# Projections and values in the banks of the shifted scores, three pairs of the next batch's scores at the head of a turn

**Profile.** The page is one execution under the profiler, slowest core; times in us unless marked ns, Lnnn a source line. Parts: engine busy times, 40 slices in busy tenths (PEclk is TensorE's granted clock), DMA queues, the critical chain, the costliest instruction groups (busy, mean ns, idle before and its releaser), DMA issues.

```text
span 1380.0 us, 18608 instructions
## 1 busy us (share of the span) xinstructions
PE 1132.5 (82%) x6488; PEld 744.8 (54%) x6488; DVE 624.2 (45%) x2243; ACT 410.7 (30%) x557; POOL 271.2 (20%) x215
## 2 busy tenths in 40 slices
PE   3798998669999998689899888888875059999992
PEld 2355655424676667556666665455543026667771
DVE  4578777460111012366666667876785100001014
ACT  2243453213111210234333444444532012221210
POOL 5333341000000000311221222223301621111111
PEclk9799999879999999789999999999996569999996
DMA  6744322190112253645542223432222412323415
GB/s 180 159 114 114 98 70 71 46 241 31 61 61 94 89 170 59 156 118 127 128 118 79 70 70 91 105 84 70 72 70 65 152 48 81 110 96 99 140 45 198
DMA packets 99289, 139.78 MB, mean 101 GB/s; under 512 B 15980, under 2 KB 81526, under 8 KB 99204
## 3 DMA queue, kind: packets, MB, share of 16 engines
q1 hardware_dynamic: 96132, 131.46, 34.5%
q0 software_dynamic: 3072, 7.22, 1.5%
HBM read 101.33 MB, written 37.92 MB: 101 GB/s over the span
## 4 chain that ended last, share of the span: by engine, by line
PE 64%; DVE 16%; issue 8%; DMA 5%; ACT 3%; POOL 3%; SPq 1%; DVEq 0%; POOLq 0%; ACTq 0%
PE PTT L1589 16%; PE PS L1600 8%; PE PS L1365 6%; PE PO L1424 5%; DVE JUNK L1067 4%; PE PM L1600 4%; PE PO L1600 4%; PE PTT L1409 4%; PE PM L1444 3%; PE PS L1388 3%; DVE MX L1062 3%; PE PTT L1559 2%; POOL expert_inputs L696 2%; PE PTT L1407 2%; ACT XINT L760 2%
## 5 line engine op out<-in xcount | busy, mean ns | idle before, releaser
L760 ACT ACTIVATE XINT<-PTT 128x1024 f32<-128x1024 f32 x160 | 160.9, 1024 | 114.1 <-PE PTT L1409 65.4
L1388 PE MATMUL PS<-STK 96*128 96x256 bf16 x768 | 142.8, 286 | 57.3 <-DVE MX L1067 26.9
L624 POOL TENSOR_TENSOR RSTD<-VE,POWH 128x2 f32<-128x2 f32 x48 | 34.3, 715 | 639.5 <-DVE VE L902 639.1
L1409 PE MATMUL PTT<-STK 99*128 99x256 bf16 (+1 forms) x768 | 137.3, 276 | 15.2 <-ACT XINT L760 11.6
L1388 PEld LDWEIGHTS PS<-STK 96*128 96x128 bf16 x768 | 56.8, 99 | 140.7 <-DVE MX L1067 57.1
L1067 DVE CUSTOM_DVE_ANT_0 JUNK<-PS,XINT 128x256 bf16<-128x256 f32 x256 | 95.4, 418 | 55.0 <-PE PS L1388 54.6
L1589 PE MATMUL PTT<-YALL,WREG 128*128 128x512 f32 x256 | 114.3, 603 | 2.4 <-issue 2.2
L1600 PE MATMUL PS<-WREG,STK 128*128 128x256 f32 x512 | 113.1, 379 | 0.0
L1589 PE MATMUL PTT<-XINT,WREG 128*128 128x512 f32 (+1 forms) x256 | 111.1, 592 | 0.8 <-issue 0.8
L1067 DVE CUSTOM_DVE_ANT_0 JUNK<-PS,YALL 128x256 bf16<-128x256 f32 x256 | 94.1, 418 | 31.4 <-issue 23.1
L1600 PEld LDWEIGHTS PS<-WREG,STK 128*128 128x128 f32 x512 | 97.3, 190 | 19.1 <-issue 6.7
(11 more groups left out here) (166 smaller groups left out, 1650.9 us busy)
## 6 DMA issues: line engine op xcount, KB each, us to landing
WREG<-in_w SPq DMA_DIRECT2D x32, 1024.0 KB, 5.9
query_key_parts<-QKP SPq DMA_DIRECT2D x24, 768.0 KB, 3.7
STK<-query_key_parts SPq DMA_DIRECT2D x96, 192.0 KB, 3.8
STK<-query_key_parts SPq DMA_DIRECT2D x96, 128.0 KB, 3.7
STK<-query_key_parts SPq DMA_DIRECT2D x96, 64.0 KB, 3.9
expert_inputs<-ZERO SPq DMA_DIRECT2D x1, 4112.0 KB, 22.3
YALL<-expert_inputs SPq DMA_DIRECT2D x8, 514.0 KB, 3.8
WREG<-in_ctxT SPq DMA_DIRECT2D x16, 256.0 KB, 3.4
```

The lines of the kernel that those rows point to most:

```text
L760: nc.scalar.activation(PT[lc][pr % 4].rearrange("p h a t -> p (h a t)"), PTT[pr % 2][:, :, :].rearrange("p h k -> p (h k)"), ACT.Exp).then ...
L1388: ins = mm(bk[:, h * T:(h + 1) * T], QS[q.par][0:KSTK, 2 * hp + h, a * P:(a + 1) * P], KS[q.par][0:KSTK, 2 * hp + h, :], start=True, stop= ...
L1409: ins = mm(bk[:, a, :], KS[t.par][0:rows, 2 * pr + h, a * P:(a + 1) * P], QS[t.par][0:rows, 2 * pr + h, :], start=(lc == 2 or (lc == 1 and ...
```

**Timings so far.**

- median of 3 runs: 1380.18 us (1379.15 to 1380.62)
- the profiled execution, its own time and its span: 1382.15 us, span 1380.0 us
- busy, share of the span: TensorE 82%, VectorE 45%, ScalarE 30%, GpSimd 20%
- TensorE busy in 35 to 200 us (attention 0): 143.12 of 165 us
- TensorE busy in 600 to 800 us (attention 1): 184.21 of 200 us
- TensorE busy in 800 to 1000 us (attention 2): 166.05 of 200 us
- from one turn's transposes to the next's, attention 0 (111.36 to 139.07): 27.71 us
- the same, attention 1 (695.47 to 726.90): 31.43 us
- one load of the stacks, from issue to landing, median: 3.8 us

**Reference program.**

```python
x = x + _L0_xattn_ref(_layernorm(x), ctx, ctx, mask, ...)   # attention 0
x = x + _L0_ffn_ref(_layernorm(x), ...)                     # top tokens of each expert
x = x + _L1_xattn_ref(_layernorm(x), ctx, ctx, ...)         # attention 1, decay by distance
x = x + _L1_ffn_ref(_layernorm(x), ...)                     # attention 2 inside, then top-2 experts

# each attention
scores = jnp.einsum('bqhd,bkhd->bhqk', q, k) / jnp.sqrt(jnp.float32(Dk))
scores = scores + decay            # attention 0: a mask instead; attention 2: neither
attn = jax.nn.softmax(scores, axis=-1)
ctx = jnp.einsum('bhqk,bhkd->bqhd', attn, V)
```

**Change tried.** The two projections go into PTT[0] bank 1 and PTT[1] bank 0, the transposes into PTT[0] bank 0 and the values into PTT[1] bank 1. The values are computed one turn later, with XNT in two copies. Three of the eight pairs of first-pass scores stand at the head of the turn, between transposes, projections, values and output projection; in the loop pair pr + 3 is computed. The transposes of the negated maxima move from the head of the next turn into the iteration pr = 6, and into a bank PS. On ScalarE the first rounding follows the projections' eviction and the second the first exponential; VectorE and GpSimd are reordered to match. The end of a turn no longer waits for the combination or the logits; the next output projection does.

```diff
+LEAD = 3
...
-        XNT = carve(WREG, 5120, CT, T)
+        XNT = [carve(WREG, at, CT, T) for at in (5120, 7168)]
...
+        PROJ = [PTT[0][:, 1, :], PTT[1][:, 0, :]]
+        nm_bf = PS[0][:, :].bitcast(BF16)[0:NPART * NH, 0:T]
 
...
+                if ls is not None:
+                    u = t.next()
+                    held(v_nmt, u.n + 1)
+                    sp.dma_start(QS[u.par][KSTK:KSTK + NPART, :, :], NMT[:, :]).then_inc(s_nml[u.par], 16)
...
+                if la is not None:
+                    pool.wait_ge(a_split, 2 * q.n + 1)
+                    nc.gpsimd.tensor_tensor(QKFLAT, QKFLAT, QKP[0], ALU.subtract).then_inc(g_split, 1)
...
+                if la == 0 and not (isinstance(t.n, int) and t.n < 0):
+                    maxima_mask()
+                if la is not None:
+                    pool.wait_ge(a_split, 2 * q.n + 2)
+                    nc.gpsimd.tensor_tensor(QKP[2], QKFLAT, QKP[1], ALU.subtract).then_inc(g_split, 1)
...
+                    act.wait_ge(p_a, 3 * q.n + 1)
+                    rows = PTT[0][:, 0, :]
                     if la == 2:
                         for c in range(CT):
-                            ins = nc.scalar.activation(XNT[:, c, :], PS[0][:, c * T:(c + 1) * T], ACT.Identity,
+                            ins = nc.scalar.activation(XNT[q.par][:, c, :], rows[:, c * T:(c + 1) * T], ACT.Identity,
                                                        bias=LNP[:, 1, c:c + 1], scale=LNP[:, 0, c:c + 1])
                     else:
-                        ins = nc.scalar.copy(XNT.rearrange("p a t -> p (a t)"), PS[0][:, :])
+                        ins = nc.scalar.copy(XNT[q.par].rearrange("p a t -> p (a t)"), rows)
                     ins.then_inc(a_bank, 1)
-                    act.wait_ge(p_a, 4 * q.n + 2)
                     wait(act, g_split, 2 * q.n)
                     for i, w in enumerate(projections(la)):
-                        if i == 1:
-                            act.wait_ge(p_a, 4 * q.n + 3)
+                        act.wait_ge(p_a, 3 * q.n + 2 + i)
                         bias = BQ4[r] if w == 0 else BQK[r][:, 1]
                         for c in range(CT):
-                            ins = nc.scalar.activation(QK32[:, w, c, :], PS[1 - i][:, c * T:(c + 1) * T], ACT.Identity,
+                            ins = nc.scalar.activation(QK32[:, w, c, :], PROJ[i][:, c * T:(c + 1) * T], ACT.Identity,
                                                        bias=bias[:, c:c + 1], scale=0.25 if w == 0 else 1.0)
                         ins.then_inc(a_bank, 1)
+                    high_parts()
                     if lc is None:
-                        high_parts()
                         middle_parts()
                 if lc is not None:
                     for pr in range(NH // 2):
...
                         nc.scalar.activation(PT[lc][pr % 4].rearrange("p h a t -> p (h a t)"),
                                              PTT[pr % 2][:, :, :].rearrange("p h k -> p (h k)"), ACT.Exp).then_inc(a_exp, 1)
                         if pr == 0 and la is not None:
-                            high_parts()
-                        if pr == 2 and la is not None:
                             middle_parts()
-                        if lr is not None and pr == (3 if lr == 0 else 7):
+                        if lr is not None and pr == 5:
                             router_input(routed(lr, t.n - 1), lr)
...
+                def negated_maxima_rows():
+
+                    dve.wait_ge(p_nm, t.n + 2)
+                    if t.n >= 0:
+                        dve.wait_ge(s_nml[t.par], 16 * (t.m + 1))
                     nc.vector.tensor_copy(NMT[:, :], nm_bf).then_inc(v_nmt, 1)
...
+                pair_scores(0)
+                if lp == 0:
+                    wait(dve, p_a, 3 * (z.n - 1) + 1)
+                    for a in range(TT):
+                        norm_apply(st, 0, XNS, prepared_rows, a, powers, v_xn)
+                elif lp == 2:
+                    for a in range(TT):
+                        norm_apply(st, 0, UALL[:, bass.ts(z.batch(lp), TT), :], prepared_rows, a, powers, None)
+                    normed_rows = lambda a: UALL[:, z.batch(lp) * TT + a, :]
+                pair_scores(1)
+                if ls is not None:
+                    u = t.next()
+                    dve.wait_ge(p_v, u.n + 1)
+                    wait(dve, p_pv, QUADS * (u.n - 1))
+                    nc.vector.tensor_tensor(
+                        VA[u.par][:, :, :, 1:1 + HD], PTT[1][:, 1, :].rearrange("p (a h d) -> p a h d", a=TT, h=NH),
+                        BV[ls % 2][:, :].rearrange("p (h d) -> p h d", h=NH).unsqueeze(1).to_broadcast([P, TT, NH, HD]),
...
+                pair_scores(2)
...
+                pair_scores(3)
+                score(4, 0)
...
+                score(7, 1)
...
+                if ls is not None:
+                    negated_maxima()
...
+                if ls is not None:
+                    negated_maxima_rows()
...
+                if lc is not None:
+                    turn_group(3)
+                    h = Steps(dve, v_ot, HEAD_STEPS * t.n + 7)
+                    invert(h)
+                    scale(h)
+                    turn_back(h, t, 1)
...
-                if i == 1:
-                    pe.wait_ge(a_bank, 3 * q.n + 1)
-                bk = PS[1 - i]
...
-            def scores(q, hp, a, before, projected):
+                ins.then_inc(p_v, 1)
+
+            def scores(u, hp, a):
 
                 k = 2 * hp + a
                 if k in (0, NH // 2):
-                    pe.wait_ge(s_stk[q.par][2 * k // NH], 16 * RUNS * (q.m + 1))
+                    pe.wait_ge(s_stk[u.par][2 * k // NH], 16 * RUNS * (u.m + 1))
+                if k == 1:
+                    wait(pe, v_nmt, u.n)
+                wait(pe, v_bank, 16 * u.n + k - 1)
                 bk = PS[(k + 1) % 2]
-                if k < 2 and projected is not None:
-                    pe.wait_ge(a_bank, projected + 2 + k)
-                else:
-                    pe.wait_ge(v_bank, before + max(k - 1, 0))
                 for h in range(2):
-                    ins = mm(bk[:, h * T:(h + 1) * T], QS[q.par][0:KSTK, 2 * hp + h, a * P:(a + 1) * P],
-                             KS[q.par][0:KSTK, 2 * hp + h, :], start=True, stop=True)
+                    ins = mm(bk[:, h * T:(h + 1) * T], QS[u.par][0:KSTK, 2 * hp + h, a * P:(a + 1) * P],
+                             KS[u.par][0:KSTK, 2 * hp + h, :], start=True, stop=True)
                 ins.then_inc(p_s, 1)
...
+                if j == 0:
+                    pe.wait_ge(v_va, t.n + 1)
...
-                z, q, y = t.next(3), t.next(2), t.next(-1)
-                before = t.done(2) + 16 * t.done(1)
-                projected = None if la is None else 3 * q.n
-                if lc is not None:
-                    pe.wait_ge(v_nm, 6 * (t.n + 1))
-                    alone(pe)
-                    for a in range(TT):
-                        ins = nc.tensor.transpose(nm_bf[:, a * P:(a + 1) * P],
-                                                  NMP[:, a, :, :].rearrange("p i h -> p (i h)"), identb)
-                    ins.then_inc(p_nm, 1)
+                z, q, u, y = t.next(3), t.next(2), t.next(), t.next(-1)
+
+                def pair_scores(hp):
+                    if ls is not None:
+                        for a in range(TT):
+                            scores(u, hp, a)
+
+                if la is not None:
+                    if q.n % NB == 0 and q.n < 2 * NB:
+                        pe.wait_ge(s_w[la], 80)
+                    pe.wait_ge(v_xn, q.n + 1)
+                    for ct in range(CT):
+                        for a in range(TT):
+                            ins = nc.tensor.transpose(PTT[0][:, 0, ct * T + a * P:ct * T + (a + 1) * P], XNS[:, a, ct * P:(ct + 1) * P], ident)
+                    ins.then_inc(p_a, 1)
+                pair_scores(0)
+                if la is not None:
+                    project(q, la, 0)
+                pair_scores(1)
+                if la is not None:
+                    project(q, la, 1)
+                if ls is not None:
+                    values(u, ls)
                 if lo is not None:
+                    wait(pe, v_log, routed_before(t))
+                    wait(pe, v_comb, combined_before(t))
                     pe.wait_ge(v_ot, HEAD_STEPS * t.n)
                     for a in range(TT):
                         for i in range(PAIRS):
                             ins = mm(PM[:, a * C:(a + 1) * C], OT[:, i, a * P:(a + 1) * P], WO[lo % 2][:, i, :],
                                      start=(i == 0), stop=(i == PAIRS - 1))
                     ins.then_inc(p_wo, 1)
-                if la is not None:
...
-                    alone(pe)
-                    for ct in range(CT):
-                        for a in range(TT):
```

(200 more changed lines are left out.)

87 lines of the change are left out of this document (14 added, 73 removed).

**Forecast.** TensorE was taken to hold the other engines, with the chain through the DMA keeping a turn at about 26.5 us or more. 1380 - 26 (full turns) + 8 (fills) + 1 (exponentials) = 1363 us, range 1340 to 1390 us.

**After the run.** Run time went up by 1.3%.

The changed kernel takes 1397.64 us (median of 4 runs, 1395.99 to 1399.96) against 1379.88 us on the same chip: ratio 1.013, interval 1.0112 to 1.0148, so it is slower by 1.3%.

A forecast was written before the change was run, and what follows sets the result against it.

The forecast's parts named there:

- About 2 us a turn: TensorE's short waits in a full attention turn: two removed, part of the small score waits too, together about 2 us.
- waiting for VectorE before the transposes of the negated maxima: At a turn's opening: 28.1 and 12.9 us over all turns, to go by moving the transposes to the loop's end.
- The wait of the projections for ScalarE's copy: Projections wait 1.20 us for the copy of the transposed rows; the first pair of scores was to stand in between.
- The chain through splits, store and loads: Stacked rows land 27 us after a turn's start, wanted half a us into the next: no turn under about 26.5 us.
- The prediction's way to the other side: The chain sets the turn at 28.5 us in two layers: about 1393 us; slower by over 0.2% given 0.22.
- 24 full turns: Full attention turns: each was to get 1.1 us shorter, 26 us in all.
- ScalarE's exponentials: In the last iterations, which have no scores, they were to bind more: 1 to 2 us in all.
- The two fills: Where the pipeline fills, scores block the projections behind a load they wait for anyway: 4 us each, 8 us back.

The follow-up runs named there:

- kernel without head pairs: The changed kernel with its banks, values and roundings, but all eight score pairs in the loop and negated maxima transposed behind it: 1460.95 us, ratio 1.0574.

**Why the prediction was wrong.**

The forecast was 1363 us, and the changed kernel took 1397.6 us, 1.3% more than the 1379.9 us before. The main cause is twofold. In attention 0 a turn grew from 27.7 to 29.94 us, because VectorE came late to the reads of the scores that TensorE was waiting to overwrite; the five turns took 11.2 us more, 1.5 us of it in one where the clock fell. And the four stretches where the pipeline fills or empties grew by 12.0 us, in three of them because the new order left TensorE waiting with nothing between. Attention 2 gave 9.1 us back.

- **About 2 us a turn was to go, from two waits.** The step that failed first, and it had the larger wait mis-sized. The prediction counted 28.1 + 12.9 us of waiting for VectorE before the transposes of the negated maxima. Of the 28.1 us, 26.2 us are idle time of the queue that loads weights; TensorE's matmuls waited 17.2 us there in all 24 turns, 0.7 us a turn, and 0.26 us in a turn of attention 2. Nor did this wait vanish at its new place, two iterations behind the last maxima: it is 22.2 us now. In attention 0 it fell (1.32 to 0.51 us a turn), in attention 1 it rose from 0.47 to 1.50 us. The wait of the projections for ScalarE's copy stood in attention 2 alone; there it fell from 1.20 to 0.67 us a turn, not to nothing.
- **VectorE was left out.** The sum had TensorE's waits and the chain of loads, and no row on how VectorE's own queue meets a head that holds scores. VectorE had to finish the last heads and the normalisation statistics of batch t+3 before the first pair: 1.35 us of waiting a turn. In the loop an apply of the router's normalisation stood ahead of a read and took 1.65 us beside a subtraction on GpSimd, against 0.41 us for the same instruction with GpSimd idle: 2.22 us of waiting. Three moves in attention 0 together took the turn from 29.94 to 27.48 us: VectorE's apply behind the read, GpSimd's subtraction ahead of its other work, and VectorE's read of the first pair ahead of the statistics. With VectorE's apply moved alone the turn was 28.4 us, and 30.8 us where a load came late; with GpSimd's subtraction moved alone it was 29.13 us, with these two 28.82 us.
- **The chain through splits, store and loads was to take 27 us and keep a turn at 26.5 us or more.** Near in length in attention 2, where loads begin 19.8 us after the transposes, but no load stopped TensorE in the seven turns there, and two of them took 25.4 and 26.3 us. Wrong in attention 0: it was read off a turn of attention 2 and carried over. There the second subtraction was put behind the router's power, the bias and the mask, and ended 19.7 us after the transposes instead of 13.5 us. The prediction's way to the other side, the chain as the length of a turn, gave 1393 us; that its time was near is chance, as the chain was only the second limit: no load stopped a turn at 29.94 us, and a load stopped one (2.50 us) as soon as VectorE's wait was out of the way.
- **24 full turns were to gain 1.1 us each.** From the end of each fill to the last transposes there are 5 full turns of attention 0, 5 of attention 1 and 7 into attention 2. They changed by +2.2, -0.2 and -1.3 us each. Only the last is as forecast, and not for the reasons given alone: TensorE's waits for ScalarE's exponentials, which were to grow by 1 to 2 us in all, fell from 14.1 to 6.5 us over the kernel's turns.
- **The two fills were to cost 4 us each.** They cost 2.7 and 0.7 us. The stretches where the pipeline empties, for which the sum had only those 1 to 2 us, cost 3.3 and 5.4 us. In the kernel with the three moves the four stretches were 17.6 us longer than before the change. With TensorE's order altered there alone (the projections ahead of the head pairs in the filling turns, values and output projection between the waits in the emptying ones) 14.9 us came back in them, and the kernel took 1377.0 us against 1381.2 us. Of this the first fill gave 0.3 us: there the order was not the cause, and what made it longer stays open.

VectorE's stretched instruction agrees with what the Trainium skill states in "SBUF — State Buffer", section "Who interferes with whom": one of VectorE's port pairs is shared with GpSimd, a VectorE instruction in a mode that uses both pairs contends for it, and whoever issues first has the shared pair for the whole instruction while the other is blocked. By that rule an apply in such a mode that starts within GpSimd's instruction is held to the end of it; the trace agrees for the one beside the subtraction, which ended at 136.81 us, the subtraction at 136.65 us. It does not agree for the first apply of that turn, at 132.58 us, which took 0.69 us beside a mask conversion that ran on to 134.45 us, nor for one in the kernel with GpSimd's subtraction moved, which took 0.37 us within such a conversion. There the measurement decides: slower by 0.3 us or not at all, and not held.

How the 12.0 us split between idle time and a lower clock behind it was not separated by a run.

**What to carry to other kernels.**

When work moves to the head of a pipeline's turn, write down for every engine what stands in its queue at that moment, not only for the engine with the load: an engine that comes late to the two banks it reads in turn costs a wait for each of them, here 1.05 and 0.30 us. Before a wait is priced, ask whose idle time the row is: here most of it belonged to weight loads and not to the matmuls. Read a chain off every stage in which it is to hold, as the same lines can stand in another order there. And count the turns that fill and empty the pipeline as cases of their own: here they were as dear as all full turns of one stage, and putting them right turned 1.3% slower, together with three moves in one stage, into 0.3% faster.

**What the runs showed of the hardware.**

The granted clock fell to 1.2 GHz behind waits of very different length, and no length of a single wait tells it apart in these traces. In the changed kernel four turns of attention 0 hold a wait of 2.1 to 2.2 us. In three of them the clock stayed at 1.00 (in 137 to 142 us, for one); in the fourth it was 0.50 from 167.5 to 170.5 us, and one matmul of 512 columns took 0.63 us there, 0.38 us at full clock. In a turn of attention 2 it was 0.50 from 925.5 to 928 us, and the longest wait ahead of it was 1.05 us. In the kernel without head pairs TensorE waited 2.42 us up to 141.70 us, and the projections behind took 6.02 us for sixteen matmuls, 3.62 us at full clock; but the granted clock was 0.50 already in 138 to 139.2 us, before that wait began, and behind equal waits that ended at 81.24 and 173.50 us it was 1.00.

The same instruction on VectorE took 0.41 us with GpSimd idle, 0.69 us in one case and 0.37 us in another beside a conversion on GpSimd, and 1.65 us beside a subtraction of two tensors; small ones of 0.18 us took 0.49 and 0.61 us beside a conversion.
